# A graph network's edge pass: visits of four tiles that read a ring of gathered rows

## The diff under test

- A group and a visit have four tiles instead of two: 404 groups and 452 visits a layer, in 113 steps of four visits. A step still covers 16 tiles.
- GpSimd gathers each of the 1,616 tiles of a layer once, in edge order, into a ring of 48 tiles. Visits read the ring at addresses loaded into registers from a table; the weighted rows go to a buffer of their own with two slots. A place in the ring is refilled when the last visit that reads it has been weighed.
- The indices of the gathers come from memory by transfers, sixteen tiles each, instead of from a table that TensorE and ScalarE made at the start.
- The loads of window numbers and ring places are made without bounds checks, and the window loads come later in VectorE's step.
- TensorE's step begins with two tiles of sums, ahead of the turned logits. VectorE makes the one-hot matrix of step n+2 earlier, and weighs visit by visit.
- The slots of the tables and weighted rows go from four to two.

```diff
-BT = 2
+BT = 4
 BE = BT * P
-GV = 8
+GV = 4
 GT = GV * BT
 GE = GT * P
-SLOTS = 4
+SLOTS = 2
...
+RING = 48
+LOTS_RING = RING // LOT
+SET = 16
+SETS = TILES // SET
...
     def windows(engine, n):
 
-        return nc.values_load_multi_w_load_instructions(T.win[0:1, bass.ds(n * GV, GV)], (engine,), min_val=0,
-                                                        max_val=NT - 1)[1]
+        return nc.values_load_multi_w_load_instructions(
+            T.win[0:1, bass.ds(n * GV, GV)], (engine,), min_val=0, max_val=NT - 1,
+            skip_runtime_bounds_check_because="the table is clipped where it is made")[1]
+
+    def ring_tiles(n):
+
+        return nc.values_load_multi_w_load_instructions(
+            T.win[32:33, bass.ds(n * GV, GV)], (DVE,), min_val=0, max_val=RING - BT,
+            skip_runtime_bounds_check_because="the table holds remainders by the ring's length")[1]
...
-            def step(n, u):
-                need(pool, S.idx_ready, N0 + n + 1)
-                for t in range(GT):
-                    if t % 4 == 0:
-                        need(pool, S.summed, GV * (N0 + n - GS) + (t + 4) // BT)
-                        pool.sem_inc(T.passed, 1)
-                    pool.indirect_dma_start(
-                        S.rows[:, u, t, :], None, T.rows_d[l],
-                        bass.IndirectOffsetOnAxis(ap=S.idx[:, u, t:t + 1].bitcast(U32), axis=0),
-                    ).then_inc(S.gathered[u], 16)
-            steps(pool, NG, GS, step)
+            def landed_lot(i, u, k):
+
+                c = LOTS_SET * u + k
+                round_ = IDX * LOTS_SET // LOTS_RING * uses(i, u, IDX) + c // LOTS_RING
+                need(pool, S.gathered[c % LOTS_RING], lot_landed(c, round_))
+                pool.sem_inc(S.arrived, 1)
+
+            def step(i, u):
+                first = isinstance(i, int) and i < IDX
+                need(pool, S.idx_in[u % 3], indices_in(IDX - 3 + u % 3, IDX - 3 + u % 3) if first else indices_in(i, u))
+                free = None
+                if not isinstance(i, int) or i * SET >= RING:
+                    free = nc.values_load_multi_w_load_instructions(
+                        T.free_at[0:1, bass.ds(i * LOTS_SET - LOTS_RING, LOTS_SET)], (POOL,), min_val=0,
+                        max_val=NB - 1)[1]
+                for k in range(LOTS_SET):
+                    if free is not None:
+                        need(pool, S.weighed, GV * N0 + free[k] + 1)
                         pool.sem_inc(T.passed, 1)
+                    for j in range(LOT):
+                        at = (LOTS_SET * u + k) % LOTS_RING * LOT + j
+                        pool.indirect_dma_start(
+                            S.rows[:, at, :], None, T.rows_d[l],
+                            bass.IndirectOffsetOnAxis(ap=S.idx[:, u, k * LOT + j:k * LOT + j + 1].bitcast(U32), axis=0),
+                        ).then_inc(S.gathered[at // LOT], 16)
+                    if k > 0:
+                        landed_lot(i, u, k - 1)
+                    elif not isinstance(i, int) or i > 0:
+                        landed_lot(i - 1, u - 1, LOTS_SET - 1)
+            steps(pool, SETS, IDX, step)
+            landed_lot(SETS - 1, (SETS - 1) % IDX, LOTS_SET - 1)
...
-                need(dve, S.gathered[u], 16 * GT * landed(n, u))
-                el = S.rows[:, u, :, :].rearrange("p t (h k) -> p t h k", k=HD + 1)[:, :, :, HD]
-                dve.tensor_tensor(S.pre[:, :].rearrange("p (t h) -> p t h", h=HEADS), el,
-                                  S.fwd.rearrange("p (t h) -> p t h", h=HEADS), ALU.add).then_inc(S.pre_ready, 1)
-                need(dve, S.pre_ready, N0 + n + 1)
+                at = ring_tiles(n)
+                last = dve.value_load(T.win[64:65, bass.ds(n * GV + GV - 1, 1)], min_val=0, max_val=LOTS_ALL - 1)
+                need(dve, S.arrived, LOTS_ALL * l + last + 1)
+                for v in range(GV):
+                    el = S.ring[:, bass.ds(at[v] * ROW, BT * ROW)].rearrange("p (t h k) -> p t h k", t=BT, k=HD + 1)
+                    one = slice(v * BT * HEADS, (v + 1) * BT * HEADS)
+                    dve.tensor_tensor(S.pre[:, one].rearrange("p (t h) -> p t h", h=HEADS), el[:, :, :, HD],
+                                      S.fwd[:, one].rearrange("p (t h) -> p t h", h=HEADS), ALU.add
+                                      ).then_inc(S.pre_ready, 1)
...
             def step(n, u):
                 has = lambda k: not isinstance(n, int) or 0 <= n + k < NG
                 nxt, nxt2 = (u + 1) % GS, (u + 2) % GS
-                d = windows(DVE, n) if has(0) else None
                 if has(1):
                     tile_maxima(n + 1, nxt)
-                if has(0):
-                    add_sums(n, u, 0, 1, d)
+                if has(2):
+                    one_hot_t(n + 2, nxt2)
                 if has(1):
                     chain_tiles(n + 1, nxt)
+                d = windows(DVE, n) if has(0) else None
                 if has(0):
-                    add_sums(n, u, 1, 2, d)
+                    add_sum(n, u, 0, d[0])
                 if has(1):
                     maxima(n + 1, nxt)
+                    below_max(n + 1, nxt)
+                    at = ring_tiles(n + 1)
+                    weigh(n + 1, nxt, (0,), at)
...
                 if has(0):
+                    sum_up(n, u, 0, 2)
                 if has(1):
                     turn_logits(n + 1, nxt)
...
```

More of the change, by code:

```diff
@@ L33 @@
 CH = -(-NB // P)
+TILES = GROUPS * BT
+LOT = BT
+RING = 48
+LOTS_RING = RING // LOT
+SET = 16
+SETS = TILES // SET
+LOTS_SET = SET // LOT
+LOTS_ALL = TILES // LOT
+LAG = -(-(NT - 1) // GV) + 2
+IDX = 6 * RING // SET
+assert IDX - LAG > 3
+RECIP_BITS = 16
+RECIP = -(-(1 << RECIP_BITS) // (RING // BT))
+assert all(g * RECIP >> RECIP_BITS == g // (RING // BT) for g in range(GROUPS))
+assert SETS * SET == TILES and RING % SET == 0
 VP = CH * P
@@ L150, in edge_tables @@
         edge = sb("edge", [1, 1 + BT * (P + 1)])
-        banks = [ctx.enter_context(nc.psum_tensor(f"tp{i}", [P, 512], F32)) for i in range(8)]
+        banks = [ctx.enter_context(nc.psum_tensor(f"tp{i}", [P, 512], F32)) for i in range(4)]
         loaded, iotas, step, gathered, turned, evacuated, stored, shifted, dtab, flagged, peeked = map(sem, (
@@ L157, in edge_tables @@
         blocks = [(j, c) for j in range(BT) for c in range(CH)]
-        lots = [(w, blocks[i:i + 4]) for w in range(2) for i in range(0, len(blocks), 4)]
+        lots = [blocks[i:i + 4] for i in range(0, len(blocks), 4)]
         with nc.Block() as block:
@@ L188, in _ @@
                 link(dve.memset(edge[:, 1:1 + BT * (P + 1)], NEG), "edge")
-                dve.wait_ge(gathered, 2 * CH * 16)
-                link(dve.tensor_copy(src_f[:, :, :], src_v[:, :, :]), "src_f")
+                dve.wait_ge(gathered, CH * 16)
                 for c in range(CH):
@@ L218, in _ @@
                 for c in range(CH):
-                    for table, rows in ((src_v, src_groups), (dst_v, dst_groups)):
-                        pool.indirect_dma_start(
-                            table[:, c, :], None, rows,
-                            bass.IndirectOffsetOnAxis(ap=group_idx[:, c:c + 1].bitcast(U32), axis=0),
-                        ).then_inc(gathered, 16)
+                    pool.indirect_dma_start(
+                        dst_v[:, c, :], None, dst_groups,
+                        bass.IndirectOffsetOnAxis(ap=group_idx[:, c:c + 1].bitcast(U32), axis=0),
+                    ).then_inc(gathered, 16)
             @block.tensor
             def _(pe):
[L227 to L230, removed]
+                pe.wait_ge(step, done["locm"])
+                for i, lot in enumerate(lots):
                     for k, (j, c) in enumerate(lot):
-                        t = nc.tensor.transpose(banks[i % 8][:, k * P:(k + 1) * P],
-                                                (locm if w else src_f)[:, c, j * P:(j + 1) * P], T.ident[:, :])
+                        t = nc.tensor.transpose(banks[i][:, k * P:(k + 1) * P], locm[:, c, j * P:(j + 1) * P],
+                                                T.ident[:, :])
                     t.then_inc(turned, 1)
@@ L237, in _ @@
             def _(act):
-                for i, (w, lot) in enumerate(lots):
+                for i, lot in enumerate(lots):
                     act.wait_ge(turned, i + 1)
                     for k, (j, c) in enumerate(lot):
-                        out = (T.neg_loc if w else T.src_t)[:, c * P:(c + 1) * P, j]
-                        nc.scalar.activation(out, banks[i % 8][:, k * P:(k + 1) * P], ACT.Copy,
-                                             scale=-1.0 if w else 1.0).then_inc(evacuated, 1)
+                        nc.scalar.activation(T.neg_loc[:, c * P:(c + 1) * P, j], banks[i][:, k * P:(k + 1) * P],
+                                             ACT.Copy, scale=-1.0).then_inc(evacuated, 1)
             @block.sync
@@ L249, in _ @@
                 sp.wait_ge(step, done["win"])
[L250 to L253, removed]
```

(140 more changed lines are left out.)

94 lines of the change are left out of this document (49 added, 45 removed).

## The computation

```python
def _gat_layer(x, W, al, ar, b, src, dst, apply_act):
    h = (x @ W).reshape(N_NODES, HEADS, HEAD_DIM)
    el = jnp.einsum('nhd,hd->nh', h, al)
    er = jnp.einsum('nhd,hd->nh', h, ar)
    e = jax.nn.leaky_relu(el[src] + er[dst], negative_slope=NEG_SLOPE_ATTN)
    m = jax.ops.segment_max(e, dst, num_segments=N_NODES)
    ex = jnp.exp(e - m[dst])
    s = jax.ops.segment_sum(ex, dst, num_segments=N_NODES)
    a = ex / s[dst]
    msg = h[src] * a[:, :, None]
    out = jax.ops.segment_sum(msg, dst, num_segments=N_NODES)
...
```

## Baseline

| what | before |
|---|---|
| time, median of 3 runs | 7940.73 us (7939.53 to 7944.96) |
| profiled execution | 7936.73 us, span 7935.1 us |
| PE busy (TensorE matmul) | 5491.6 us, 69% |
| DVE busy (VectorE) | 4984.4 us, 63% |
| ACT busy (ScalarE) | 3088.5 us, 39% |
| POOL busy (GpSimd) | 5211.9 us, 66% |
| mean granted TensorE clock | 0.711 |
| moved by DMA | 1066.09 MB |

### Its profile

How to read it: one execution, slowest core, us unless ns; L and a number is a source line. 1 busy time by engine, 2 the same in 40 slices (tenths; PEclk the granted TensorE clock), 3 DMA queues, 4 the chain that set the end, 5 groups by cost and what they waited for, 6 DMA issues and landing times. The chain is left out here.

```text
span 7935.1 us, 130202 instructions
## 1 busy us (share of the span) xinstructions
PE 5491.6 (69%) x21430; PEld 3821.0 (48%) x21431; DVE 4984.4 (63%) x10864; ACT 3088.5 (39%) x8603; POOL 5211.9 (66%) x5484
## 2 busy tenths in 40 slices
PE   4947777777777576766666667666667676767856
PEld 2535454445544454444444445444444444444555
DVE  5756666666666566666666666566666666665434
ACT  2434444444444344444443434434344444442122
POOL 1167777777777477777777775577777777773243
PEclk8966766776777767667676767776667767666578
DMA  2145555555555355555555553444444444443225
GB/s 68 67 133 151 150 149 148 149 150 150 150 149 144 111 150 148 150 148 149 146 148 143 148 142 102 126 135 138 136 137 137 132 134 132 134 132 108 75 94 180
DMA packets 545717, 1066.09 MB, mean 134 GB/s; under 512 B 157880, under 2 KB 328869, under 8 KB 545254
## 3 DMA queue, kind: packets, MB, share of 16 engines
q0 software_dynamic: 261984, 737.08, 35.6%
q1 hardware_dynamic: 277034, 319.60, 12.4%
q10 hardware_dynamic: 6364, 6.40, 0.2%
HBM read 943.32 MB, written 119.17 MB: 134 GB/s over the span
## 5 line engine op out<-in xcount | busy, mean ns | idle before, releaser
L641 POOL DMA_INDIRECT g_rows<-rows_d,idx x5136 | 4904.8, 955 | 1651.6 <-issue 1534.8
L935 PE MATMUL sum_ps<-g_rows,hot 128*128 128x264 f32 x10272 | 3912.5, 537 | 20.6 <-DVE acc L777 10.4
L935 PEld LDWEIGHTS sum_ps<-g_rows,hot 128*128 128x128 f32 x10272 | 2573.4, 268 | 698.0 <-issue 160.1
L777 DVE TENSOR_TENSOR acc<-acc,sum_ps 128x264 f32 x2568 | 1092.0, 425 | 962.3 <-PE sum_ps L935 828.8
L838 ACT ACTIVATE square<-row,neg_loc 128x128 f32<-128x128 f32 x5136 | 1644.6, 391 | 100.9 <-ACT hot L841 5.6
L853 ACT ACTIVATE ex_ps<-below_m 128x128 f32<-128x128 f32 x321 | 90.4, 282 | 3658.2 <-DVE below_m L753 3658.2
L761 DVE TENSOR_TENSOR g_rows<-g_rows,ex_ps 128x2048 f32<-128x2048 f32 x642 | 1463.9, 2281 | 0.0
L899 PE MATMUL turn_ps<-ident,e 128*128 128x128 f32 x321 | 136.7, 426 | 1532.6 <-DVE e L696 1532.6
L841 ACT ACTIVATE hot<-square,one 128x512 f32<-128x512 f32 x1284 | 926.8, 722 | 148.2
L899 PEld LDWEIGHTS turn_ps<-ident,e 128*128 128x128 f32 x321 | 55.7, 174 | 1656.8 <-issue 1262.8
L702 DVE TENSOR_TENSOR_SCAN er_ps<-flags,turn_ps 128x128 f32<-128x128 f32 x321 | 137.6, 429 | 969.3 <-issue 967.5
(11 more groups left out here) (259 smaller groups left out, 5223.8 us busy)
## 6 DMA issues: line engine op xcount, KB each, us to landing
loc_row<-loc_d SPq DMA_DIRECT2D x321, 512.0 KB
g_rows<-rows_d,idx POOLq DMA_INDIRECT x5136
slots_d<-blank SPq DMA_DIRECT2D x214, 258.0 KB
flags<-flag_d SPq DMA_DIRECT2D x2568, 8.1 KB
x_slots<-slots_d SPq DMA_DIRECT2D x56, 258.0 KB, 2.8
rows_d<-g_rows SPq DMA_DIRECT2D x14, 924.0 KB, 4.2
c_y<-homes_d SPq DMA_DIRECT2D x14, 896.0 KB, 10.3
chains<-chain_d SPq DMA_DIRECT2D x642, 0.5 KB
```

The source lines that it names most:

```text
L641: pool.indirect_dma_start(S.rows[:, u, t, :], None, T.rows_d[l], bass.IndirectOffsetOnAxis(ap=S.idx[:, u, t:t + 1].bitcast(U32), axis=0),) ...
L777: dve.tensor_tensor(w, w, S.sum_ps[v % SUMS][:, 0:ROW], ALU.add).then_inc(S.added, 1)
L935: i = nc.tensor.matmul(S.sum_ps[v % SUMS][:, 0:ROW], S.hot[:, u % 2, t, :], S.rows[:, u, t, :], start=(j == 0), stop=(j == BT - 1))
```

## Expected

GpSimd's gathers almost set the pace, VectorE's chain nearly as long. Steps: 339 x 18.9 = 6,407 us against 321 x 20.4 = 6,548 us, 141 us less, and some 40 us less elsewhere: 7,760 us, range 7,560 to 7,950 us.

## Measured

Change in run time: -4.5%.

| what | before | after |
|---|---|---|
| time, median of 4 runs each | 7941.17 us (7939.53 to 7944.96) | 7583.92 us (7581.32 to 7593.58) |
| ratio, 95% interval | | 0.9552 (0.9535 to 0.9568) |
| profiled execution, its span | 7936.73, 7935.1 us | 7586.06, 7584.5 us |
| mean granted TensorE clock | 0.711 | 0.788 |

What follows compares the result with a forecast made beforehand.

Steps and rivals of the forecast that it cites:

- Gathers almost set the pace before, with VectorE's chain nearly as long: Edge passes before: sixteen gathers take 20.4 us of a 20.48 us step; VectorE waits for rows only 5.1 us in 400.
- 288 gathers less take 366 us from GpSimd: GpSimd in the edge passes: 4,848 gathers remain, 288 fewer at 1.27 us each, so 366 us less.
- VectorE then sets more of the end, at some 18.9 us a step: Edge-pass step: additions save 1.7 us, issue 2.6 us, new loads and additions cost about 1.5 us; some 18.9 us a step.
- Some 40 us from smaller tables and from steps with fewer gathers: Smaller tables at the start and steps that need fewer gathers: some 40 us less.
- The strongest way to the other side: VectorE, TensorE, ScalarE waits keep 20.5 us steps; 18 added steps cost 369 us: about 8,310 us; chance of slower 0.16.
- TensorE's earlier start and the halved additions help VectorE: VectorE's step: four of eight sum additions dropped, 1.7 us; TensorE starts sums before turned logits, whose wait no longer delays them.

## Looking back

### Why the predicted gain came out low, point by point

The main cause of the measured 357 us is that two limits were lifted together: the bounds checks on VectorE's and TensorE's register loads made the chain through VectorE 20.0 to 20.8 us a step long, and without them it is 17.1 us (both measured in the old kernel with a quarter of the gathers left out), so that a step goes at the pace of GpSimd's gathers; the ring then cuts the gathers from 16 to 14.3 a step. With the checks alone taken out of the old kernel it took 7,823 us, 114 us less, and was bound by its 5,136 gathers. The rest of the change brings the other 240 us: three layers of 107 x 20.23 us become three of 113 x 18.45 us, 6,493 to 6,253 us. That is the net of two things: 288 gathers fewer at 1.268 us, as they took there, are 365 us less on GpSimd, and the 4,848 left became dearer, 1.298 us each with the idle time before them, 145 us more. Likewise, with one gather added to each sixteen, 5,151 in all, the changed kernel took 8,008 us, 184 us more than the old one without checks. Neither half brings the gain alone: with the checks put back into the changed kernel it took 8,358 us, 420 us more than before, and when a quarter of the gathers was left out of the old kernel, checks in place, it became only 37 us faster.

The checks act on the chain in two places: between those two kernels with fewer gathers, VectorE's idle time ahead of the first scan fell by 2.3 us a step and its waits for TensorE's sums by 1.1 us. How much of the second is TensorE's own checks and how much its granted clock, 0.710 with checks and 0.792 without, no run separates.

- *Gathers almost set the pace before, with VectorE's chain nearly as long.* Half right. They were level in the first layer (20.0 us bare chain, 20.2 us for 16 gathers). In the other two layers the chain alone was the limit, 20.8 us a step whether it gathered 16 tiles or 12. Its stretch of issue ahead of the first scan was 195.4 us in 74 steps of the first layer, 2.6 us each, but 190.8 us in 58 steps of the second, 3.3 us each; why it is longer there was not tried. The 400 us read for the forecast lay in the first layer.
- *288 gathers less take 366 us from GpSimd.* The direction was right, the size too large: its time for gathers, with the idle time before them, fell by 265 us. A gather with all that stands before it went from 1.277 to 1.298 us.
- *VectorE then sets more of the end, at some 18.9 us a step.* This step failed, and it cost most of the error. GpSimd sets the end of the changed kernel, as the 303 added gathers show, which cost 424 us; VectorE's chain is shorter. The terms that I listed were 20.5 us less 1.7 us for sum additions, less 2.6 us of issue, plus 1.5 us for ring loads and smaller additions: 17.7 us, and the bare chain measures 17.1 to 17.3 us. The 18.9 us did not follow from them. The larger of 17.7 us and the gathers' 18.2 us, with something for the ring, would have given 18.2 to 19.2 us a step; 18.4 to 18.5 us was measured. So, by the steps read in each layer, the 339 steps took 6,253 us where I had 6,407 us, 154 us less. The 321 old steps, which I put at 6,548 us, came to 6,610 us, 62 us more. These two, less the 40 us of the next point, make up the 176 us by which the forecast of 7,760 us was high.
- *Some 40 us from smaller tables and from steps with fewer gathers.* Little of it came: between the first and the last scan of each layer the profiled span lost 340 of its 351 us, so some 11 us are left for everything else, and the first gather begins 11 us sooner.
- *The strongest way to the other side: the chain keeps a step at 20.5 us, new loads eat what was freed, and 18 added steps cost 369 us, about 8,310 us.* This is about what the changed kernel does when its loads are checked: 20.5 to 20.9 us a step and 8,358 us. What decided between the forecast and this rival was the checks alone. On the old kernel, where eight checks a step were taken out on VectorE and eight on TensorE, 967.5 - 218.1 = 749 us of VectorE's idle time ahead of the first scan went, 2.3 us a step, 0.29 us for each of VectorE's checks.
- *TensorE's earlier start and the halved additions help VectorE.* Not shown to matter for the time. VectorE's waits for sums did go, 828.8 us before and 8.5 us after. But the old order without checks has a bare chain of 17.1 us, no longer than that of the new one (17.1 to 17.3 us, with a quarter of its gathers left out). The new order does carry more register loads at that length, 17 a step on VectorE instead of 9.

### What to carry to other kernels

When two limits lie within a few per cent of each other, lifting one pays only up to the other: starve or free each by itself, as with a quarter of the gathers left out, before counting on either. Idle time named "issue" in front of an instruction on a chain that sets the step is worth a look at the register loads there: here 967.5 us of it ahead of the first scan went when the bounds checks did. Where a table is clipped when it is made, leave the check out before making more such loads. In a sum, read the step time in every layer, and take the larger of the limits' own sums rather than a number between them.

### What the runs showed of the hardware

Nearly all gathers that last longer run beside one VectorE instruction. In the timeline from 1000 to 1800 us after, 46 of 618 gathers took more than 1.03 us, and 42 of these overlap the one-hot comparison on VectorE, which covers 2,048 bf16 elements a partition in 0.73 us; before, it was 19 of 633, 18 of them beside it. From the timeline after (start, duration):

```profile
2006.57 0.94 POOL L691 DMA_INDIRECT g_rows<-rows_d,idx  x1 [0.30 <-issue]
...
2009.24 1.39 POOL L691 DMA_INDIRECT g_rows<-rows_d,idx  x1 [0.30 <-issue]
...
2009.78 0.73 DVE L748 TENSOR_SCALAR hot_t<-loc_row,col 128x2048 bf16<-128x2048 bf16 x1
```

The gather of 0.94 us is undisturbed; the one of 1.39 us ends 0.12 us after the comparison beside it. The Trainium skill, "SBUF — State Buffer", section "SBUF: two separate sides", says that GpSimd cannot write the descriptors of its transfers while VectorE runs an instruction in a two-port mode; these rows agree with that, though no row shows the mode. The mean gather went from 955 to 975 ns, about 97 us over 4,848. The comparison meets no more gathers than before, 50 in that window against 58, but 42 of these took more than 1.03 us against 18; why, in its new place in the step, was not tried.

The granted TensorE clock rose from 0.711 to 0.754 when the checks alone were taken out of the old kernel, and to 0.788 in the changed kernel. No run separates what that is worth; in both of these kernels the step goes at the pace of GpSimd's gathers, not of TensorE.
